# Loads of the fill issued by two engines instead of one

**Profile.** One profiled execution on the slowest core, in us unless ns is written; L12 is line 12 of the kernel. 1 busy time (PEld: TensorE's weight loads), 2 busy tenths in 40 slices (PEclk: granted clock), 3 DMA queues, 4 the chain that ended last, 5 costly groups with the idle time before them and its releaser, 6 DMA issues.

```text
span 1506.5 us, 26112 instructions
## 1 busy us (share of the span) xinstructions
PE 1435.2 (95%) x8538; PEld 1384.6 (92%) x8538; DVE 1196.1 (79%) x2449; ACT 982.2 (65%) x956; POOL 1080.7 (72%) x1274
## 2 busy tenths in 40 slices
PE   1659999999999999999999999999999999999998
PEld 1549999999999999999999999999999999999998
DVE  4767888888888888888888888888888888888863
ACT  2456676667666766676666666676767676766671
POOL 2458777877787777777777778777877787778751
PEclk9969999999999999999999999999999999999999
DMA  3322343334333433343334333433343333333341
GB/s 94 98 63 59 78 87 77 77 77 88 75 77 77 90 73 77 77 90 73 77 79 88 73 77 81 86 73 78 81 85 75 78 81 83 77 79 81 74 81 46
DMA packets 302680, 118.15 MB, mean 78 GB/s; under 512 B 284018, under 2 KB 292603, under 8 KB 302660
## 3 DMA queue, kind: packets, MB, share of 16 engines
q1 hardware_dynamic: 302660, 117.90, 37.0%
HBM read 15.89 MB, written 33.82 MB: 33 GB/s over the span
## 4 chain that ended last, share of the span: by engine, by line
PE 92%; DVE 3%; ACT 2%; DMA 1%; issue 1%; POOL 1%; SPq 0%; DVEq 0%; POOLq 0%
PE p_f L411 20%; PE p_f L412 20%; PE p_f L413 20%; PE p_a L411 6%; PE p_a L413 6%; PE p_a L412 6%; PE p_b L411 3%; PE p_b L412 3%; PE p_b L413 3%; PE p_a L432 2%; DMA g_b<-in_k_half 1%; PE p_b L571 1%; DVE size L269 0%; SPq L299 0%; DMA h_t<-kpad 0%
## 5 line engine op out<-in xcount | busy, mean ns | idle before, releaser
L411 PE MATMUL p_f<-wa_hi,h_hi 128*128 128x386 f32 (+1 forms) x1560 | 536.6, 344 | 2.7 <-issue 1.7
L412 PE MATMUL p_f<-wa_lo,h_hi 128*128 128x386 f32 (+1 forms) x1560 | 529.9, 340 | 0.0
L413 PE MATMUL p_f<-wa_hi,h_lo 128*128 128x386 f32 (+1 forms) x1560 | 529.1, 339 | 0.0
L1101 DVE BATCH_NORM_STATS2 st<-h 128x6 f32<-128x512 f32 x260 | 167.2, 685 | 183.4 <-ACT h L694 176.8
L411 PEld LDWEIGHTS p_f<-wa_hi,h_hi 128*128 128x128 f32 x1560 | 297.0, 190 | 6.1 <-issue 3.1
L412 PEld LDWEIGHTS p_f<-wa_lo,h_hi 128*128 128x128 f32 x1560 | 294.9, 189 | 2.5
L413 PEld LDWEIGHTS p_f<-wa_hi,h_lo 128*128 128x128 f32 x1560 | 294.3, 189 | 0.0
L709 ACT ACTIVATE h_t<-h 128x2048 uint16<-128x2048 uint16 x65 | 124.3, 1912 | 177.7 <-DVE h L1162 177.7
L843 POOL TENSOR_TENSOR g_a<-g_a,g_b 128x1024 f32<-128x1024 f32 x64 | 154.1, 2408 | 46.1 <-DVE g_b L1116 46.1
L806 POOL TENSOR_TENSOR power<-wave,size 128x128 f32<-128x128 f32 x64 | 29.6, 462 | 198.2 <-ACT wave L602 198.2
L895 POOL TENSOR_TENSOR h_lo<-h_t,h_hi 128x1024 fp32r<-128x1024 f32 x65 | 156.8, 2412 | 13.6 <-ACT h_hi L726 13.6
(11 more groups left out here) (175 smaller groups left out, 3139.9 us busy)
## 6 DMA issues: line engine op xcount, KB each, us to landing
out<-res SPq DMA_DIRECT2D x129, 256.0 KB, 3.0
x_in<-in_x SPq DMA_DIRECT2D x64, 128.0 KB, 2.1
res<-in_L_ffn_W_base SPq DMA_DIRECT2D x8, 512.0 KB, 3.5
h_turned<-h_halves SPq DMA_TRANSPOSE x65, 4.3
h_turned<-h_t SPq DMA_TRANSPOSE x65, 4.3
biases<-in_L_ffn_lora_A SPq DMA_DIRECT2D x8, 64.0 KB, 2.9
h<-in_L_ffn_lora_B SPq DMA_DIRECT2D x1, 512.0 KB
h_t<-kpad SPq DMA_DIRECT2D x1, 512.0 KB, 5.0
```

The lines of the kernel that those rows point to most:

```text
L411: pe.matmul(o, x_hi, y_hi, start=start, stop=False)
L412: pe.matmul(o, x_hi, y_lo, start=False, stop=False)
L413: return pe.matmul(o, x_lo, y_hi, start=False, stop=stop)
L1101: ins = dve.bn_stats(st[:, s, half, :], src[:, 512 * half:512 * half + 512])
```

**Old kernel.**

| what | value |
| --- | --- |
| median of 3 runs | 1511.26 us (1508.83 to 1512.29) |
| profiled execution | 1508.34 us, span 1506.5 us |
| TensorE matmul busy | 1435.2 us, 95% of the span |
| VectorE, ScalarE, GpSimd busy | 1196.1, 982.2, 1080.7 us |
| granted TensorE clock, mean | 0.989 |
| first product of the loop starts | 85.02 us |
| DMA over the span | 118.15 MB, mean 78 GB/s |

**Task.**

```python
h = tokenizer(x, log_dt, B, inv_A_real, A_imag, 1024)        # S4D kernel with C = x
h = concatenate([broadcast(cls_tok), h], axis=1)             # (64, 129, 1024)
# the convolution's kernel K, once for all tokens
Omega = exp(-2j * pi * arange(L) / L)
g = 2.0 / step * ((1.0 - Omega) / (1.0 + Omega))
c = 2.0 / (1.0 + Omega)
denom = g[:, None] - Lambda[None, :]
cauchy = lambda v: (v[None, :] / denom).sum(-1)
at_roots = c * (k00 - k01 * (1.0 / (1.0 + k11)) * k10)       # four cauchy sums
K = ifft(at_roots, L).real
u = layernorm(h); h = h + irfft(rfft(u, 2 * L) * rfft(K, 2 * L))[..., :L] + D * u
x = layernorm(h)
base = x @ W_base.T + b_base
weights = sparsemax(x @ W_router.T + b_router)               # 8 experts
h = h + base + einsum(x @ lora_A, weights, lora_B)           # rank 16
```

**Patch.** The loads of the tokenizer's `B` and powers, of the first two blocks of `W_base`, of the identity and Fourier tables, of the router, of the eight pieces of `lora_A` and of the first two input tiles leave SyncE's list. ScalarE issues them, in the same order among themselves, ahead of its first instruction. Semaphores and buffers are the same.

```diff
@@ -309,16 +309,10 @@
                 load(small[:, 4, 2 * n:2 * n + 2], raw(a[name], 0, [[0, 2], [2, N], [1, 2]]), "ld_s4")
             load(s4_cos, raw(a["k_half"], 0, [[LH, 2], [0, N], [1, LH]]), "ld_s4")
             load(s4_sin, raw(a["k_half"], L, [[LH, 2], [0, N], [1, LH]]), "ld_s4")
-            load(ssm_b, a["L0_tok_B"], "ld_ssm")
-            load(powers[:, :], a["k_powers"], "ld_ssm")
-            for i in range(2):
-                load(res[:, i, :], a["L0_ffn_W_base"][i * P:(i + 1) * P, :], f"ld_w{i % 2}")
-            load(ident4[:, :], a["k_ident"], "ld_const")
             load(sm(8, NB), raw(a["k_half"], 0, [[NB, P], [1, NB]]), "ld_s4b")
             load(sm(9, NB), raw(a["k_half"], L, [[NB, P], [1, NB]]), "ld_s4b")
             load(small[0:1, 10, 0:1], raw(a["L0_attn_D"], 0, [[1, 1], [1, 1]]), "ld_s4b")
             load(twiddle, a["k_twiddle"], "ld_s4b")
-            load(router_rows, a["L0_ffn_W_router"], "ld_r")
 
             def load_w(i):
                 sp.wait_ge(S["w_cent"], i - 1)
@@ -326,12 +320,6 @@
 
             load_w(2)
             load_w(3)
-            for k in range(NB):
-
-                load(ar_raw[:, k, 0:ER].rearrange("p (e r) -> p e r", e=E),
-                     raw(a["L0_ffn_lora_A"], k * P * RK, [[RK, P], [L * RK, E], [1, RK]]), "ld_ar")
-            for t in (1, 2):
-                load(x_in[:, t % 2, :], x_tiles[:, t - 1, :], f"ld_x{t % 2}")
             sp.wait_ge(S["s4_sum"], 1)
             load(lora_b, a["L0_ffn_lora_B"].rearrange("e r o -> (e r) o"), "ld_misc")
             load(cls_row, a["cls_tok"].rearrange("a b l -> (a b) l"), "ld_misc")
@@ -601,6 +589,21 @@
                     act.wait_ge(S["power_done"], t - 1)
                 act.activation(wave[:, :, :, :], angle[:, :, :, :], ACT.Sin, scale=TWO_PI).then_inc(S["waves"], 1)
 
+            def load(dst, src, s):
+                act.dma_start(dst, src).then_inc(S[s], 16)
+
+            load(ssm_b, a["L0_tok_B"], "ld_ssm")
+            load(powers[:, :], a["k_powers"], "ld_ssm")
+            for i in range(2):
+                load(res[:, i, :], a["L0_ffn_W_base"][i * P:(i + 1) * P, :], f"ld_w{i % 2}")
+            load(ident4[:, :], a["k_ident"], "ld_const")
+            load(router_rows, a["L0_ffn_W_router"], "ld_r")
+            for k in range(NB):
+
+                load(ar_raw[:, k, 0:ER].rearrange("p (e r) -> p e r", e=E),
+                     raw(a["L0_ffn_lora_A"], k * P * RK, [[RK, P], [L * RK, E], [1, RK]]), "ld_ar")
+            for t in (1, 2):
+                load(x_in[:, t % 2, :], x_tiles[:, t - 1, :], f"ld_x{t % 2}")
             mean_w(0)
             act.wait_ge(S["ssm_r"], 1)
             act.activation(sin_om, phase, ACT.Sin).then_inc(S["ssm_s"], 1)
```

**Predicted.** The fill's wait for the second table was taken as the bound; minus 2 us for the weights and plus 3 us for `lora_A` gave about plus 1 us: 1512.3 us, no measurable change, range 1506.5 to 1518.

**Effect.** Change in run time: +0.3%.

The changed kernel takes 1514.11 us (median of 20 runs, 1511.88 to 1515.99), the kernel before 1509.09 us (20 runs, 1506.91 to 1512.29): ratio 1.003, 95% interval 1.0023 to 1.0037, about 5 us slower.

The account below looks back on a forecast made before the run.

Parts of the forecast that it names:

- The place and the rigid shift: In the fill, only the landing of the second table, `s4_cos` and `s4_sin`, counts; whatever lies behind follows it rigidly.
- The two engines: From 10 to 12 us, 0.13 busy at 51 GB/s means the tables run on two of sixteen DMA engines: 10.3 us.
- the rate of about 300 GB/s: Between 12 and 20 us weights and identity share the engines at this rate; perhaps 2 of the 14.07 us wait.
- The weights early: Weights and identity start some 8 us earlier and are mostly through when the tables start: minus 2 us.
- SyncE issues them no earlier: Nothing that moves to ScalarE's queue was issued ahead of the two tables, so their issue gains nothing.
- `lora_A` inside the tables' stretch: The eight loads fall into the tables' stretch instead of 34 to 42 us: plus 1 to 5 us, taken as 3.
- The weights' earlier arrival is hidden: Weights arrive before ScalarE takes the first block at 23.34 us, but the chain of waits doesn't pass through them.

**Why the prediction missed the slowdown.**

The forecast was no measurable change, plus 1 us. Measured: plus 5.0 us (1514.11 against 1509.09 us), inside the stated range of 1506.5 to 1518 us, but clear of no change. That it came so near is partly luck: the sum had two terms, and one had the wrong sign (the weights, minus 2 us, measured plus 3.5 us) while the other was too large (`lora_A`, plus 3 us, measured about plus 1.1 us).

**Main cause.** VectorE's arithmetic for the convolution's kernel waits for a group of eight loads, the two tables last. Seven of the eight run on two of the sixteen DMA engines, since their sources have an outermost size of 2. In one queue, SyncE's, the 1.4 MB of weights, identity and small tables stood behind this group and could hardly hold those two engines. In a second queue, ScalarE's, they get there first, or in between, and VectorE's start moved from 21.79 to 26.39 us. From 4 to 8 us SyncE's queue, which carries the group, moved 0.03 MB instead of 0.11 MB, while ScalarE's moved 0.96 MB. With these loads alone in the second queue the start was 25.29 us (3.50 us of the 4.60), with the `lora_A` loads alone 23.11 us (1.32 us). An estimate explains the larger part: the two engines moved 51 GB/s, 25.5 each; 1.44 MB spread evenly over sixteen engines are 90 KB each, 3.5 us. For `lora_A` no such estimate holds: in the kernel before its pieces of 64 bytes moved at 96 GB/s, 6 for each engine, and 33 KB each would be 5.5 us.

**The place and the rigid shift: right, within 1.5 us.** The prediction said that only the landing of the two tables counts and that all behind it follows. The landing moved by 4.60 us and the kernel by 5.0 us. With the group loaded in halves, over all engines, the landing moved by minus 4.46 us from before (17.33 us) and the kernel by minus 5.0 us (1504.84 against 1509.82 us). With the weights alone in the second queue the landing moved by 3.50 us and the kernel by only 2.2 us (1511.06 against 1508.88 us).

**The two engines: right.** 0.13 of sixteen engines at 51 GB/s was read as two engines. In halves, the tables took 6.82 us from the first issue to the last landing instead of 13.90 us with the same bytes. The Trainium skill's page "DMA: Bandwidth & Descriptors" has in "Rules for kernel authors" that an outermost dimension below 16 confines a transfer to at most that many engines; the trace agrees, with 0.13 of the sixteen busy. One row was read too widely: the rate of about 300 GB/s was taken for 12 to 20 us, where the trace has 305 and 301 GB/s from 14 to 18 us and 123 and 104 GB/s on either side; the sum doesn't rest on it.

**The weights early: the step that failed. Minus 2 us was forecast, plus 3.5 us measured.** The prediction credited the tables with quieter engines once the weights are through. With the weights alone in the second queue the tables' wait did get shorter, but by only 1.0 us (13.04 against 14.07 us), and the weights had taken their time from the two engines before that, from the loads of the group that stand ahead of the tables. Nor does it help to let them start later: with ScalarE held back until the tables were issued, the issue was at 7.74 us again, the wait grew to 17.54 us, and the start came at 25.30 us, as late as without. The same page of the Trainium skill says in "Queues, rings and completion order" that each engine takes turns between the queues it has work for; the trace agrees, with 46 packets of each queue from 22 to 24 us of the changed kernel, and with the tables' wait 3.5 us longer when the weights ran beside them in a second queue.

**"SyncE issues them no earlier": true, but it left out that SyncE could issue them later.** The second table was issued at 13.31 us instead of 7.70 us, because one issue of a 1 KB load took 5.21 us while the weights moved. It took 5.02 us also with `lora_A` back in SyncE's queue. The late issue is not a second cost beside the weights' 3.5 us: with the issue back at 7.74 us the start was as late.

**`lora_A` inside the tables' stretch: plus 3 us was taken, about plus 1.1 us measured.** VectorE's start was 26.39 us with these loads in the second queue and 25.29 us with them back in SyncE's. The two queues passed packet for packet, and the tables still moved 46 packets in 2 us beside `lora_A` where they had moved 50 alone. Fewer pieces did not help: in pieces of 512 bytes instead of 64 ScalarE issued them in 4.18 us instead of 15.61 us, and VectorE's start was 27.68 us, 1.29 us later than with the short ones. What the price of these loads goes by is not shown.

**The weights' earlier arrival is hidden: right, and less than that.** ScalarE was issuing until 23.89 us and reached the first block of weights at 25.18 us, later than the 23.34 us of before.

Open: what holds a single issue back. In SyncE's queue it is seen only behind loads that lie on two engines, also in the kernel before (3.35 us for the load right behind the tables), and it is gone when they are spread (at most 0.98 us ahead of the last table); no run tells how much SyncE's queue holds. In ScalarE's queue the many short pieces of `lora_A` hold the issues too. Open as well: whether a second queue costs anything once the group is spread, since the halves were not run with all loads in one queue.

**What to carry to other kernels.**

One queue in program order is a priority list: a second issuing engine gives no second set of DMA engines, and it lets the loads that can wait overtake the loads that can't. Before loads are split over queues, look at which engines the critical loads run on; a busy share of 0.13 with the engines otherwise idle was worth more than any reordering tried here (plus 5.0 us for the changed kernel, minus 5.0 us for the same two queues with the critical loads spread). Price a moved load by the time that its own pieces take on the engines that the critical load uses: for the weights that gave 3.5 us and 3.50 us was measured, for the short pieces of `lora_A` it gave 5.5 us where 1.1 to 1.3 us was measured. Ask also whether it delays the issue.

**What the runs showed of the hardware.**

An issue of a transfer isn't always short: most took 0.4 to 0.6 us, but 5.21 us was seen for a load of 1 KB, and 7.53 us for the load right behind the two tables when these were put first. On ScalarE eight loads of 64 KB in 64-byte pieces took 15.61 us of its queue behind the weights and 7.65 us with nothing ahead of them, and in 512-byte pieces, behind the weights, 4.18 us.

Two queues with work at the same time passed packet for packet: 46 of SyncE's with the tables and 46 of ScalarE's, nearly all `lora_A`, from 22 to 24 us of the changed kernel. With 4 KB pieces of weights beside them, SyncE's queue with the tables moved 0.07 MB in 4 us instead of 0.21 MB.

TensorE's clock in the fill differs between profiles: the same 32 small products took 270 ns at the median in the profile before, most of them at a granted clock of 1.00 (2.4 GHz), and 416 ns in the profile after, most of them at 0.50 (1.2 GHz). The first product of the loop moved by 6.6 us there, where the medians differ by 5.0 us.
